# Segment memory: head results kept in token order, and a strided read in the output projection

## The diff under test

`at` holds each head's tokens in order, so the two writes of the memory stage are contiguous. `project_out` reads block i as every sixteenth element of the whole tile: 1,024 elements, 16 elements (64 bytes) apart. The columns of the product then come in another order: a half of the heads for both batches in each bank. So the four moves to `yt` permute differently, and the transposes wait for all four of them instead of two.

```diff
-def project_out(core, at, weights, acc, in_order=lambda yt: yt):
+def project_out(core, at, weights, acc, in_order):
...
+    rows = at[:, :, :].rearrange("p h t -> p (h t)").rearrange("p (r i) -> p i r", i=HEADS)
...
-                    nc.scalar.activation(a_hi[:, s:s + 1, :], at[:, bass.ds(h, 1), :], ACT.Identity).then_inc(a_hi_ready, 1)
+                    nc.scalar.activation(a_hi[:, s:s + 1, :], rows[:, bass.ds(h, 1), :], ACT.Identity).then_inc(a_hi_ready, 1)
...
-                    here = in_order(yt[:, c, b * SEQ:(b + 1) * SEQ])
+                    here = in_order(yt[:, c, :], b)
...
-                    nc.vector.tensor_tensor(a_lo[:, s:s + 1, :], at[:, bass.ds(h, 1), :],
+                    nc.vector.tensor_tensor(a_lo[:, s:s + 1, :], rows[:, bass.ds(h, 1), :],
...
-                pe.wait_ge(yt_ready, DC * (t // TPB + 1))
+                pe.wait_ge(yt_ready, DC * BATCH)
...
         def at_rows(h, b):
 
-            return at[:, :, :].rearrange("p i (b h r) -> p b h r i", b=BATCH, h=HEADS)[:, b, bass.ds(h, 1)]
-
-        def by_rows(bank):
-
-            return bank.rearrange("p a (r i) -> p a r i", i=HEADS)
-
-        def in_order(yt):
-
-            return yt.rearrange("p (g h q) -> p h g q", g=NSEG, h=HEADS)
+            return at[:, bass.ds(h, 1), b * SEQ:(b + 1) * SEQ]
+
+        def in_order(yt, part):
+
+            parts = yt.rearrange("p (s k h q) -> p k h s q", s=BATCH * NSEG, k=BATCH, q=QS)
+            return parts[:, part]
...
-                        A(at_rows(HP * turn + h, b), by_rows(ps[:, DB:DB + 1, :]), ACT.Identity,
+                        A(at_rows(HP * turn + h, b), ps[:, DB:DB + 1, :], ACT.Identity,
...
-                        V.scalar_tensor_tensor(here, by_rows(ps[:, AT[z]:AT[z] + 1, :]), beta[:, 0, bass.ds(HP * turn + h, 1)], here,
+                        V.scalar_tensor_tensor(here, ps[:, AT[z]:AT[z] + 1, :], beta[:, 0, bass.ds(HP * turn + h, 1)], here,
```

## The program it belongs to

```python
def step(carry, seg):                      # qq, kk, vv: (B, H, 64, 128)
    ...
    att = beta * att_mem + (1.0 - beta) * att_dot
    out = att.reshape(Bsz, SEG, H * DV) @ Wo
    return ((mem_new, z_new), out)
```

## Baseline

| what | value |
|---|---|
| time, median of 3 runs | 2456.43 us (2454.56 to 2456.98) |
| the profiled execution's own time | 2450.68 us |
| its span in the profile | 2448.9 us |
| PE, DVE, ACT, POOL busy, share of the span | 81%, 58%, 47%, 30% |
| mean granted TensorE clock | 0.909 |
| the eight turns | about 1435 to 1835 us of the span |
| `project_out`, first `a_hi` to last add | 1835.0 to 1890.4 us |

### One profiled run, no edit

The page is one execution under the profiler, slowest core; times in us unless marked ns, Lnnn a source line. Parts: engine busy times, 40 slices in busy tenths (PEclk is TensorE's granted clock), DMA queues, the critical chain, the costliest instruction groups (busy, mean ns, idle before and its releaser), DMA issues. The chain is left out here.

```text
span 2448.9 us, 40406 instructions
## 1 busy us (share of the span) xinstructions
PE 1979.1 (81%) x12109; PEld 1636.2 (67%) x12109; DVE 1424.4 (58%) x4016; ACT 1160.3 (47%) x3316; POOL 736.3 (30%) x947
## 2 busy tenths in 40 slices
PE   2689999598488689999689499999988658888976
PEld 1567777497367657777489488788876347777763
DVE  6766665422478566666612465566664447777873
ACT  1244444221278334444322377777773136766751
POOL 0344443132055054444133000000013114554531
PEclk6799999799599699999889799999999779999998
DMA  0200000596111200000199200000000111111101
GB/s 25 95 1 1 1 1 1 196 331 235 37 36 27 95 1 1 1 1 1 61 321 328 78 14 14 13 13 13 21 2 25 43 37 38 33 36 36 34 1 41
DMA packets 103196, 140.15 MB, mean 57 GB/s; under 512 B 14022, under 2 KB 65772, under 8 KB 102508
## 3 DMA queue, kind: packets, MB, share of 16 engines
q1 hardware_dynamic: 96428, 123.90, 16.2%
q0 software_dynamic: 4416, 12.06, 1.3%
q10 hardware_dynamic: 2176, 2.10, 0.3%
HBM read 108.93 MB, written 11.27 MB: 49 GB/s over the span
## 5 line engine op out<-in xcount | busy, mean ns | idle before, releaser
L1869 POOL TENSOR_TENSOR prob<-prob,share 128x256 f32<-128x256 f32 (+3 forms) x384 | 254.5, 668 | 284.6 <-DVE share L2004 279.7
L845 POOL TENSOR_TENSOR prob<-prob,share 128x128 f32<-128x128 f32 (+3 forms) x256 | 184.7, 721 | 326.1 <-DVE share L902 325.6
L943 ACT ACTIVATE pt_hi<-ps 128x128 fp32r<-128x128 f32 (+3 forms) x256 | 112.1, 438 | 289.1 <-PE ps L994 289.1
L895 DVE TENSOR_REDUCE shift<-ps 128x1 f32<-128x128 f32 (+3 forms) x256 | 124.8, 488 | 178.8 <-PE ps L986 178.7
L1916 ACT ACTIVATE prob<-ps,shift 128x256 f32<-128x256 f32 (+3 forms) x384 | 192.0, 500 | 47.1 <-DVE shift L1997 40.7
L2012 DVE TENSOR_TENSOR pt_lo<-ps,pt_hi 128x256 fp32r<-128x256 f32 (+3 forms) x384 | 173.7, 453 | 65.1 <-ACT pt_hi L1927 55.5
L1927 ACT ACTIVATE pt_hi<-ps 128x256 fp32r<-128x256 f32 (+3 forms) x384 | 157.9, 411 | 98.4 <-PE ps L2091 95.6
L2091 PE MATMUL ps<-ident,prob 128*128 128x128 f32 x864 | 164.9, 283 | 40.5 <-DVE pt_lo L2012 31.1
L1997 DVE TENSOR_REDUCE shift<-ps 128x1 f32<-128x256 f32 (+3 forms) x384 | 172.0, 448 | 35.1 <-PE ps L2081 32.8
L984 PE MATMUL ps<-kt,qt 128*128 128x128 f32 (+3 forms) x512 | 184.8, 444 | 5.1 <-POOL qt L852 3.3
L1535 PE MATMUL ps<-xt,up 128*128 128x128 f32 x1472 | 176.6, 279 | 0.0
(11 more groups left out here) (451 smaller groups left out, 5494.8 us busy)
## 6 DMA issues: line engine op xcount, KB each, us to landing
up<-in_L_ffn_w SPq DMA_DIRECT2D x92, 512.0 KB, 6.4
dn<-in_L_ffn_w SPq DMA_DIRECT2D x46, 512.0 KB, 5.1
queries_in<-u SPq DMA_DIRECT2D x96, 128.0 KB, 2.3
keys_in<-u SPq DMA_DIRECT2D x80, 64.0 KB, 2.0
wq<-in_L_ffn_wq SPq DMA_DIRECT2D x2, 2048.0 KB
wo<-in_L_ffn_wo SPq DMA_DIRECT2D x2, 2048.0 KB, 15.7
given<-rows SPq DMA_DIRECT2D x4, 1024.0 KB
back<-made SPq DMA_DIRECT2D x8, 256.0 KB, 4.7
```

The costliest lines, as they stand in the source:

```text
L845: nc.gpsimd.tensor_tensor(prob[:, d, 0:keys(n)], prob[:, d, 0:keys(n)], share[:, d, :].to_broadcast([P, keys(n)]), ALU.mult).then_inc(p_no ...
L1869: nc.gpsimd.tensor_tensor(prob[:, d, 0:keys], prob[:, d, 0:keys], share[:, d, :].to_broadcast([P, keys]), ALU.mult).then_inc(p_normed, 1)
```

## Timing with the edit

About level: a run takes 0.48% more time than it did.

The changed kernel takes 2469.59 us (median, 2461.66 to 2470.55), the kernel before 2456.55 us beside it. The ratio is 1.0048, 95% interval 1.0026 to 1.0069: about 12 us slower. The profiled execution took 2461.66 us, its span is 2459.9 us; it is the shortest of the four, the others took 2469.25 to 2470.55.

The account below looks back on a forecast made before the run. The prediction took the two-slot loop of matmuls, a_hi and a_lo to bound the output projection: +17.4 us for reads, about +1 for waits, less about 1.2 and perhaps 1 for writes, net +16: 2472 us, range 2457 to 2477.

Parts of the forecast that it names:

- The loop: Output projection: matmuls, a_hi and a_lo refilling a slot sum to 5.83 us for two heads; nothing hides longer a_hi or a_lo.
- The read pays like the write: Output projection: a strided read was taken to cost the same as a strided write, 1.06 ns more per element on ScalarE.
- Its size: Output projection: 1.09 us more on each a_hi and a_lo, 2.18 for first fill and each of seven refills, +17.4 us.
- The waits at both ends: Projection's start gains about 1.2 us after the last turn's four VectorE writes; its end loses about 1 waiting for four evictions.
- The turns: Memory stage: ScalarE's shorter writes inside the turns give perhaps 1 us back.
- The net: Whole kernel: +16 us, 2472 us, range 2457 to 2477; chance of slower by over 0.2% 0.78.
- the reads' term: Output projection: strided reads in a_hi and a_lo add 17.4 us over the first fill and seven refills.
- The other side: Output projection: 64-byte-stride reads go at full rate, giving 2454 us, not slower; chance within 0.2% 0.14, faster 0.08.
- the 2 to 4 us of gains: Whole kernel, if strided reads cost nothing: gains of 2 to 4 us, less the later transposes, remain, giving 2454 us.

## Afterwards

### Why the kernel became slower, and where the prediction was right and wrong

The main cause: in the output projection ScalarE (a_hi, the rounded part) and VectorE (a_lo, the rest) now read each block of 1,024 elements with 64 bytes between elements. That takes 1.98 us instead of 1.06, and 1.93 instead of 1.23. Both lie, one behind the other, on the loop that refills one of two slots, so two heads take 7.4 us instead of 5.8. With the reads made contiguous and all else as changed the kernel took 2455.43 us, a ratio of 1.0002 (0.9989 to 1.0014) to the kernel before. With the strided reads alone put into the kernel before it took 2470.08 us, 1.0055 (1.0032 to 1.0079). The whole change is 1.0048.

**The loop.** The prediction said that nothing hides a longer a_hi or a_lo, since matmuls, a_hi and a_lo of a slot add up to the 5.83 us that two heads take. That was right, but for a name: the loop that it read is that of a pair's second head, not of its first. For a pair's second head after the change, the sum is 3.10 to the start of a_hi, 1.99 for it, 0.24 to the start of a_lo, 1.92 for it and 0.15 to TensorE: 7.40 us, and this is what the trace shows. The proof is the run that changed two slots to four. There a_hi took 2.08 us and a_lo 2.04, slower still, yet TensorE ran 46.2 us without a gap where two slots needed 60.4, and the kernel took 2450.77 us.

**The read pays like the write.** The prediction took the cost of a strided read, which no row showed, from that of a strided write. That was right in kind, for both engines. Runs that read the same number of elements at other distances show where the cost sets in: VectorE took 1226 ns at 4 and at 8 bytes between elements, 1986 at 16 and 1926 at 64; ScalarE 1062 at 4, 1132 at 8, 2051 at 16 and 1984 at 64. The Trainium skill ("SBUF — State Buffer", Specifications (TRN2)) says of SBUF's 16-byte cachelines that full bandwidth needs at least two accesses in each line. The runs agree for VectorE; ScalarE's 70 ns at 8 bytes are a little off the rule.

**Its size was the step that missed.** The prediction set 1.09 us more on each a_hi and each a_lo, thus 2.18 us for the first fill and each of seven refills, 17.4 in all. Measured were 0.92 and 0.70 us. The first fill took 1.83 us more instead of 2.18, and each of the seven turns 1.61 (7.45 against 5.84): 13.1 in all. Another 0.55 us, which the prediction didn't have, is the first head, whose matmuls stayed longer at the lower clock (4.70 us before, 5.25 after). The 1.09 came from a bad pair of rows: the strided write of 1154 ns had its scale from a tile, the contiguous move of 610 ns had a constant one. The same write made contiguous takes 688 ns. From this pair a strided element costs (1154 - 688) / 512 = 0.91 ns more, and (1984 - 1062) / 1024 = 0.90 is what the reads paid on ScalarE. VectorE paid less, (1926 - 1226) / 1024 = 0.68 ns. The prediction had no row for that and took the two engines as equal.

**The waits at both ends.** For transposes that wait for all four moves instead of two, the prediction added about 1 us; it was 1.09. For the last turn, where the projection waits for four writes in a row, it took off 1.2 us; it was 1.07. These two cancel, as the kernel with the whole change but contiguous reads shows (ratio 1.0002).

**The turns.** The prediction hoped for perhaps 1 us from ScalarE's shorter writes inside the turns. Nothing came: in 350 us at a granted clock of 1.00 the kernels did 2,251 and 2,252 matmuls, although ScalarE and VectorE were each 11.3 us less busy. A shorter write lengthens the waits there: ScalarE's idle time just before 24 of these writes grew from 10.7 to 13.5 us, and VectorE's from 0.0 to 3.1.

**The net.** Predicted were 2472 us and +16; measured are 2469.59 and, by the ratio, +12, within the range of 2457 to 2477. That the time came so near the 2472 is in part luck: the reads' term was over 4 us too large, and the clock went both ways. In the profiled executions the wait before the projection, its first fill, its matmuls and its end sum to -1.07 + 1.83 + 11.86 + 1.09 = +13.7 us. The rest of the difference goes with the granted clock: the last turn ran partly at 0.91 (+2.1 us with what lies before), and most of the layers after the projection at 0.94 instead of 0.92 (-4.8). They took 553.7 us here and 558.5 before. They are the same program in all kernels, and in the five other runs they took 554.4 to 558.8, so such a difference isn't owed to the change. What makes the chip grant one or the other was not tried.

**The other side.** The strongest way to a time not slower was that reads at 64 bytes go at full rate, which gave 2454 us. Of the 2 to 4 us of gains in it only 1.2 and 1 were named; with these, less 1 for the transposes, it is 2455. But at 64 bytes the reads don't go at full rate. Where the reads were almost at full rate, with 8 bytes between elements, the kernel took 2453.96 us in its one run. That fits, but weakly: the kernel before alone ranged from 2450.01 to 2463.50 us over 20 runs.

### What to carry to other kernels

When one of two sides must be strided, ask which side has slack. Here the strided writes cost ScalarE and VectorE 11.3 us of busy time each in 350 us, and the kernel only 1.07 us, at the end of the last turn. The strided reads lengthened each turn of the loop by all of the 1.6 us that the two reads of a block took longer, because two slots put both in one loop with the matmuls. Add up such a loop from the timeline first, and where the reads must be strided, more slots take them off the path. And take a surcharge from two rows that differ in nothing but the stride.

### What the runs showed of the hardware that was not expected

The step is sharp: a_lo takes 1226 ns with 8 bytes between elements and 1986 with 16, and it doesn't grow further to 64 (1926). ScalarE's a_hi has it at the same place: 1132, 2051 and 1984 ns. No distance between 8 and 16 bytes was tried.

With four slots GpSimd's `w_lo` (256 elements) often met VectorE's a_lo. For twelve of them the median was 2.19 us and the longest 2.39, against 0.74 with two slots. From the timeline with four slots:

```profile
1862.01 2.01 DVE L1125 TENSOR_TENSOR a_lo<-at,a_hi 128x1024 fp32r<-128x1024 f32 x1 [0.19 <-ACT a_hi L1110]
...
1862.18 2.39 POOL L1093 TENSOR_TENSOR w_lo<-late,w_hi 128x256 fp32r<-128x256 f32 x1
```

GpSimd starts 0.17 us into VectorE's operation and ends 0.55 us behind it, as if it had stood still meanwhile. The Trainium skill ("SBUF — State Buffer", Who interferes with whom) says that a VectorE instruction with two inputs in SBUF, as a_lo has, contends with a GpSimd instruction that reads SBUF. This row agrees. It cost TensorE nothing here, which ran without a gap. So where the two meet, a longer VectorE operation can lengthen one of GpSimd's too.
